# Prefix key rotation summed on VectorE from PSUM, finer state units, and two early weight scalings, in an eight-core attention and FFN kernel

## The chip, the cores and the metric

The program runs on 8 cores of one Trainium2 chip, every core with its own part of the work and no exchange between them. The time is the device time of the slowest core, in microseconds (us). Engines are written as the profile does: PE is TensorE, DVE is VectorE, ACT is ScalarE, POOL is GpSimd, SP is SyncE, which only issues transfers here.

## The reference, cut to what matters

```python
x = x + attn(layernorm(x))     # x: (2, 2048, 512)
x = x + ffn(layernorm(x))

# attn: H=16 query heads, HKV=4 key/value heads, DH=128, chunked linear attention
q = rope(x @ wq.T); k = rope(x @ wk.T); v = x @ wv.T
# per chunk i, state kv (128 x 128 per head):
scores  = (q_i @ k_i.T) * diag
o       = scores @ v_i + (q_i * q_dec) @ kv
kv      = blk * kv + (k_i * k_dec).T @ v_i
...
# rope(x) = x * cos + rot * sin, rot = concat([-x2, x1])

# ffn: 4-bit weights, w = (q - 7.5) * scale, plus a rank-16 LoRA, relu between
y1 = x1 @ w_up + b_up + x1 @ w_up_lora_a @ w_up_lora_b
y2 = relu(y1) @ w_down + b_down + relu(y1) @ w_down_lora_a @ w_down_lora_b
```

## The kernel before, in words

A core owns 512 tokens (4 chunks of 128) of one sequence and first works through the 12 chunks in front of them, the prefix, only to form the recurrent state. All products are fp32 made of three passes on PE: every operand is split into a high part (a cast, mostly on ACT) and a low part (full minus high, on DVE or POOL), and `split_product` (L191 to L196) multiplies low by high, high by low and high by high. The order of every engine's instructions is written out by hand, engine by engine; engines meet only in semaphores. Instructions of an engine run in that order.

A prefix chunk n passes these stations. DVE takes the LayerNorm statistics (`statistics`, L913 to L921), ACT the root, and DVE (`norm_scale`, L930 to L943) or POOL (its own `norm_scale`, L1489 to L1495) makes scale and shift; ACT normalizes (L1250); PE transposes (`transpose_x`, L623); ACT and DVE split the transposed chunk (L1272, L966, `low_of_transposed`). PE multiplies it by the key weights (`keys`, into `bank_k`, for chunk 1 into `bank_st0`) and the value weights (`values`, into `bank_v`). DVE rotates the keys (`rotate_keys`, L990 to L992: the cosine product to SBUF, two sine products to `rot`), POOL adds the two (`add_keys`, L1501), ACT and DVE split the sum (L1277, L1000, `low_keys`). ACT copies the values to SBUF (L1287); POOL multiplies them by each head's decay (`decay_values`, L1519), ACT and DVE split that (L1294, L1005, `low_decayed`). At last PE adds k times v into four PSUM banks, one for each key head g (`state_sums`).

The order on PE for chunk n is keys(n), transpose_x(n+1), values(n), state_sums(n-1). keys(n) waits until chunk n-1 is rotated out of the bank and until the low part of x(n) is there. The decayed values are handled in halves of two key heads each, `HALVES = ((2, 3), (0, 1))`: `vd[0]` for heads 2 and 3, `vd[1]` for 0 and 1. decay_values(n, u) may overwrite a half as soon as state_sums(n-1) has read it. In early chunks some heads' decay has died out, so head 0 and most of head 1 are missing there and the products are 384 columns wide up to chunk 7, 512 after it.

The head of the program is bound to transfers: eight weight pieces (4 for keys, 4 for values) arrive one by one, each is split before PE may use it (`high_weight` L1259 or L950, `low_weight` L955 or L1482; which engine makes the low part is in `LOW_ON_DVE`).

In the FFN, DVE prepares the 4-bit weights: `whole_weight(i)` scales a tile (L1083, only for tiles from `POOL_TILES` = 6 on, the first six are scaled by POOL) and adds the LoRA product from PSUM (L1087); PE's lora_product(i), issued six steps ahead, waits until whole_weight(i-2) has freed its bank. hidden(m) on ACT, high_hidden(m) on DVE (L1098) and low_hidden(m) on POOL (L1552) split the activations.

## Time and profile before

| | before |
|---|---|
| median of 3 runs | 369.51 us (367.23 to 369.6) |
| profiled execution | 367.93 us |
| its span on the slowest core | 366.1 us (cores 364.5 to 366.1) |
| granted TensorE clock, mean | 0.990 to 0.992 on all cores |
| PE busy | 353.5 us, 97% |
| DVE, ACT, POOL busy | 269.0, 187.2, 252.9 us |

The span runs from the first to the last instruction of a core. Busy is the union of an engine's instructions; the ends of matmuls are modelled, so a small idle of PE is shown about 0.17 us shorter than it is from start to start.

### The profile page before, as it was taken

The page shows a single profiled execution, that of the slowest core. Times are in us where ns is not written, and L with a number is a line of the kernel's source. Part 1 is how long each engine was busy: PE and PEld are TensorE (multiplying, and loading weights), DVE is VectorE, ACT ScalarE, POOL GpSimd, SP SyncE. Part 2 cuts the span into 40 slices and gives each one's busy share as a digit, 9 for nine tenths or more (in the row PEclk, how much of TensorE's full clock was granted, in tenths as well). Part 3 has the DMA queues.
Part 4 walks back from the last instruction along what each step waited for, and adds up shares of the span by engine and source line. Part 5 has one row for each costly group of instructions (what it writes and reads, how often), then busy time and mean ns, then how long its engine had stood idle before and what let it go on. Part 6 is the DMA issues. An engine that isn't in the chain of part 4 may idle for free.

```text
span 366.1 us, 5190 instructions; the slowest of 8 cores (364.5 to 366.1 us)
## 1 busy us (share of the span) xinstructions
PE 353.5 (97%) x1744; PEld 298.5 (82%) x1744; DVE 269.0 (73%) x450; ACT 187.2 (51%) x320; POOL 252.9 (69%) x206
## 2 busy tenths in 40 slices
PE   7898999999999999999999999999999999999995
PEld 5687888888778878888888888888898888888884
DVE  5888768877879993987566466536969997889812
ACT  4555646556567866867545564454655324231310
POOL 1456867788888874966643765564368999999950
PEclk9999999999999999989999999999999999999999
DMA  7994000001000440742053434499537899798503
GB/s 178 288 326 150 2 2 0 0 2 57 2 1 0 81 121 0 195 152 65 23 144 88 115 57 88 135 184 210 105 74 155 186 246 180 188 157 196 59 0 115
DMA packets 23641, 39.60 MB, mean 108 GB/s; under 512 B 3136, under 2 KB 5952, under 8 KB 23616
## 3 DMA queue, kind: packets, MB, share of 16 engines
q1 hardware_dynamic: 23616, 39.28, 45.2%
q8 instruction: 14, 0.23, 0.3%
q14 instruction: 11, 0.09, 0.1%
HBM read 38.22 MB, written 1.05 MB: 107 GB/s over the span
## 4 chain that ended last, share of the span: by engine, by line
PE 80%; DVE 7%; POOL 5%; issue 2%; DMA 2%; ACT 2%; SPq 1%; DVEq 0%; POOLq 0%
PE bank_st L194 13%; PE bank_st L196 13%; PE bank_st L195 13%; PE bank_tr L719 4%; PE bank_k L194 4%; PE bank_k L196 4%; PE bank_k L195 4%; PE bank_v L196 3%; PE bank_v L194 3%; PE bank_v L195 3%; PE bank_tr L194 3%; PE bank_tr L195 3%; PE bank_tr L196 3%; POOL arena L1519 2%; DMA arena<-in_x 2%
## 5 line engine op out<-in xcount | busy, mean ns | idle before, releaser
L1482 POOL TENSOR_TENSOR w_ring_r<-w_ring,w_ring_r 128x512 fp32r<-128x512 f32 (+1 forms) x67 | 91.1, 1373 | 39.4 <-ACT w_ring_r L1259 39.0
L1519 POOL TENSOR_TENSOR arena<-arena,k_decay 128x512 f32<-128x512 f32 (+3 forms) x52 | 54.4, 1072 | 11.3 <-PE bank_st L196 10.5
L1259 ACT CAST w_ring_r<-w_ring 128x512 fp32r<-128x512 f32 (+1 forms) x71 | 41.9, 607 | 39.1 <-DVE w_ring L1087 36.9
L1083 DVE SCALAR_TENSOR_TENSOR w_ring<-arena,w_ring 128x512 f32<-128x512 int32 x26 | 36.1, 1389 | 0.0
L1294 ACT CAST arena_r<-arena 128x1024 fp32r<-128x1024 f32 (+6 forms) x30 | 25.7, 869 | 17.8 <-POOL arena L1519 17.8
L194 PE MATMUL bank_st<-xt_own_r,w_ring_r 128*128 128x512 f32 (+1 forms) x96 | 34.5, 359 | 0.0
L195 PE MATMUL bank_st<-xt_own_r,w_ring_r 128*128 128x512 f32 (+1 forms) x96 | 34.2, 356 | 0.0
L196 PE MATMUL bank_st<-xt_own_r,w_ring_r 128*128 128x512 f32 (+1 forms) x96 | 34.1, 356 | 0.0
L1005 DVE TENSOR_TENSOR arena_r<-arena,arena_r 128x1024 fp32r<-128x1024 f32 (+6 forms) x30 | 32.8, 1118 | 0.8 <-ACT arena_r L1294 0.7
L1501 POOL TENSOR_TENSOR arena<-arena,rot 128x384 f32<-128x384 f32 (+1 forms) x16 | 22.6, 1415 | 13.2 <-DVE arena_r L1005 12.7
L1533 POOL TENSOR_TENSOR rot<-rot,arena 128x512 f32<-128x512 f32 x16 | 20.7, 1295 | 13.9 <-ACT rot L1311 13.9
L1552 POOL TENSOR_TENSOR kt_own_r<-kt_own,kt_own_r 128x512 fp32r<-128x512 f32 x16 | 25.1, 1572 | 3.7 <-DVE kt_own_r L1098 3.6
L1060 DVE TENSOR_TENSOR bank_tr<-bank_tr,arena 128x512 f32<-128x512 f32 x16 | 11.2, 697 | 22.3 <-PE bank_tr L196 22.3
L194 PE MATMUL bank_st<-w_ring_r,arena_r 128*128 128x512 f32 (+1 forms) x68 | 26.5, 389 | 0.0
L196 PE MATMUL bank_st<-w_ring_r,arena_r 128*128 128x512 f32 (+1 forms) x68 | 26.3, 386 | 0.0
L195 PE MATMUL bank_st<-w_ring_r,arena_r 128*128 128x512 f32 (+1 forms) x68 | 26.2, 386 | 0.0
L1539 POOL TENSOR_TENSOR states_r<-states,states_r 16x512 fp32r<-16x512 f32 x10 | 13.6, 1365 | 17.3 <-ACT states_r L1335 16.9
L194 PE MATMUL bank_st<-arena_r 128*128 128x512 f32 (+3 forms) x52 | 20.4, 392 | 3.4 <-DVE arena_r L1005 1.8
L1098 DVE CAST kt_own_r<-kt_own 128x512 fp32r<-128x512 f32 x16 | 13.2, 826 | 13.9 <-ACT kt_own L1361 13.9
L1000 DVE TENSOR_TENSOR arena_r<-arena,arena_r 128x384 fp32r<-128x384 f32 (+1 forms) x15 | 14.3, 951 | 10.4 <-ACT arena_r L1277 10.4
L194 PEld LDWEIGHTS bank_st<-xt_own_r,w_ring_r 128*128 128x128 f32 x96 | 18.2, 190 | 2.9 <-issue 0.3
L196 PEld LDWEIGHTS bank_st<-xt_own_r,w_ring_r 128*128 128x128 f32 x96 | 18.2, 190 | 2.5
(175 smaller groups left out, 1016.0 us busy)
## 6 DMA issues: line engine op xcount, KB each, us to landing
w_ring<-in_w_attn SPq DMA_DIRECT2D x32, 256.0 KB, 4.5
arena<-in_w_ffn SPq DMA_DIRECT2D x32, 256.0 KB, 5.5
w_ring<-in_w_scale SPq DMA_DIRECT2D x64, 128.0 KB, 5.5
arena<-in_x SPq DMA_DIRECT2D x5, 512.0 KB, 9.3
states<-in_lora SPq DMA_DIRECT2D x10, 256.0 KB, 4.5
w_ring<-in_w_attn SPq DMA_DIRECT2D x8, 192.0 KB, 6.4
x_own<-in_x SPq DMA_DIRECT2D x2, 512.0 KB, 10.0
arena<-in_c_q_decay SPq DMA_DIRECT2D x4, 256.0 KB, 5.1
```

The source lines that it names most:

```text
L194: pe.matmul(out, ll, rh, start=first, stop=False, **how)
L195: pe.matmul(out, lh, rl, start=False, stop=False, **how)
L196: return pe.matmul(out, lh, rh, start=False, stop=last, **how)
L1005: dve.tensor_tensor(lo, full, hi.bitcast(F32), ALU.subtract).then_inc(vd_lo_ready, 1)
L1083: dve.scalar_tensor_tensor(w_full(p), stage[u % STAGES].bitcast(I32), CENTER, w_full(p), ALU.subtract, ALU.mult)\
L1259: act.copy(w_hi(p)[:, cols], w_full(p)[:, cols]).then_inc(w_hi_ready, 1)
L1294: act.copy(hi, full).then_inc(vd_hi_ready, 1)
L1482: pool.tensor_tensor(lo, full, hi.bitcast(F32), ALU.subtract).then_inc(w_lo_pool, 1)
L1501: pool.tensor_tensor(k, k, rot_b(n)[:, c0:W], ALU.add).then_inc(k_added, 1)
L1519: ins = pool.tensor_tensor(dst[:, heads, :], v, dec, ALU.mult)
L1533: pool.tensor_tensor(rot_b(hh), rot_b(hh), sin, ALU.mult).then_inc(q_rotated, 1)
L1552: pool.tensor_tensor(lo, full, hi.bitcast(F32), ALU.subtract).then_inc(h_lo_ready, 1)
```

## The change

Four things are changed together.

1. In the prefix (n < 12) `rotate_keys` makes the two sine products first, then the cosine product in place in PSUM, then adds both from PSUM and `rot` into SBUF. DVE waits for itself twice in between (`k_turned`, `k_scaled`). POOL's `add_keys` remains for the own chunks 12 to 15 alone, and its wait on `vd_lo_ready` is gone.
2. The prefix's decayed values are handled in three units, heads 2, then 3, then 0 and 1 (`PREFIX_UNITS`), on POOL, ACT, DVE and PE.
3. Chunks 2 and 3 get a transfer and a norm each; `LN_ON_POOL` now holds only the groups of chunks 6, 7 and 8, 9, so chunks 4 and 5 have their norm on DVE. The first part of the rotation tables is two chunks instead of four and is loaded behind all eight weight pieces. `LOW_ON_DVE` moves pieces 4 and 5 to POOL, pieces 3 and 6 to DVE. The order in the first chunks is rewritten.
4. In the FFN the scalings of tiles 6 and 7 (`scale_weight`) stand in front of the loop.

```diff
-LN_GROUPS = ((0,), (1,)) + tuple((n, n + 1) for n in range(2, CHUNKS, 2)) + tuple((n,) for n in range(CHUNKS, LN_CHUNKS))
-LN_ON_POOL = (3, 4, 5)
+LN_GROUPS = ((0,), (1,), (2,), (3,)) + tuple((n, n + 1) for n in range(4, CHUNKS, 2)) + tuple((n,) for n in range(CHUNKS, LN_CHUNKS))
+LN_ON_POOL = (5, 6)
+PREFIX_UNITS = ((2,), (3,), (0, 1))
+SCALED_FIRST = 2
-    LOW_ON_DVE = (0, 1, 4, 5, 7)
+    LOW_ON_DVE = (0, 1, 3, 6, 7)
...
             src, dst, other = halves(key_bank(n)[:, :]), halves(k_tok[n % 2][2]), halves(rot_b(n))
-            dve.tensor_tensor(dst, src, table(cos_tok, heads, 2), ALU.mult)
             dve.scalar_tensor_tensor(other[:, :, 0, :], src[:, :, 1, :], -1.0, table(sin_tok, heads), ALU.mult, ALU.mult)
-            dve.tensor_tensor(other[:, :, 1, :], src[:, :, 0, :], table(sin_tok, heads), ALU.mult).then_inc(k_rotated, 1)
+            turned = dve.tensor_tensor(other[:, :, 1, :], src[:, :, 0, :], table(sin_tok, heads), ALU.mult)
+            if n >= PRE_CHUNKS:
+                dve.tensor_tensor(dst, src, table(cos_tok, heads, 2), ALU.mult).then_inc(k_rotated, 1)
+                return
+            turned.then_inc(k_turned, 1)
+            dve.wait_ge(k_turned, n + 1)
+            dve.tensor_tensor(src, src, table(cos_tok, heads, 2), ALU.mult).then_inc(k_scaled, 1)
+            dve.wait_ge(k_scaled, n + 1)
+            dve.tensor_tensor(k_tok[n % 2][2][:, c0:W], key_bank(n)[:, c0:W], rot_b(n)[:, c0:W], ALU.add)\
+               .then_inc(k_rotated, 1)
...
         for n in range(3, PRE_CHUNKS + 1):
-            rotate_keys(n)
-            for u in range(2):
-                low_decayed(n - 1, u)
+            if n == PRE_CHUNKS:
+                rotate_keys(n)
+            low_decayed(n - 1, 0)
+            low_decayed(n - 1, 1)
+            if n < PRE_CHUNKS:
+                rotate_keys(n)
+            low_decayed(n - 1, 2)
             low_of_transposed(("x", n + 1))
             if n == PRE_CHUNKS:
                 low_of_transposed(("k", n))
-            low_keys(n)
...
+            low_keys(n)
...
+        for i in range(POOL_TILES, FFN_AHEAD + SCALED_FIRST):
+            scale_weight(i)
         for i, (side, m) in enumerate(STEPS):
             if side == "up":
                 high_hidden(m)
             if i + FFN_AHEAD < len(FFN_PIECES):
+                if i >= SCALED_FIRST:
+                    scale_weight(i + FFN_AHEAD)
                 whole_weight(i + FFN_AHEAD)
...
         for n in range(2, CHUNKS):
-            if 2 < n <= PRE_CHUNKS:
-                pool.wait_ge(vd_lo_ready, 2 * (n - 1) + 1)
-            add_keys(n)
+            if n >= PRE_CHUNKS:
+                add_keys(n)
             if n < CHUNKS - 1:
-                for u in range(2):
-                    decay_values(n, u)
+                for i in range(len(units(n))):
+                    decay_values(n, i)
```

DVE before, from the rotation of chunk 3 to the next: the low parts of chunk 2's values, of x(4), of the keys, and the late weight columns.

```order
L990 TENSOR_TENSOR arena<-bank_k,arena 128x384
L991 SCALAR_TENSOR_TENSOR rot<-bank_k,arena 128x3x64
L992 TENSOR_TENSOR rot<-bank_k,arena 128x3x64
L1005 TENSOR_TENSOR arena_r<-arena,arena_r 128x1024
L1005 TENSOR_TENSOR arena_r<-arena,arena_r 128x256
L966 TENSOR_TENSOR arena_r<-bank_tr,arena_r 128x512
L1000 TENSOR_TENSOR arena_r<-arena,arena_r 128x384
L1145 TENSOR_TENSOR w_ring_r<-w_ring,w_ring_r 128x8x128
```

DVE after, the same stretch with the end of chunk 4's norm ahead of it.

```order
L965 TENSOR_SCALAR ln_nmr<-ln_mv,ln_rstd 128x1 x2
L1037 TENSOR_TENSOR arena_r<-arena,arena_r 128x512 x2
L1012 SCALAR_TENSOR_TENSOR rot<-bank_k,arena 128x3x64
L1013 TENSOR_TENSOR rot<-bank_k,arena 128x3x64
L1020 TENSOR_TENSOR bank_k<-bank_k,arena 128x384
L1022 TENSOR_TENSOR arena<-bank_k,rot 128x384
L1037 TENSOR_TENSOR arena_r<-arena,arena_r 128x256
L988 TENSOR_TENSOR arena_r<-bank_tr,arena_r 128x512
L1186 TENSOR_TENSOR w_ring_r<-w_ring,w_ring_r 128x8x128
L935 BN_STATS ln_stats<-arena 128x6 x2
L938 BN_AGGR ln_mv<-ln_stats 128x2 x2
L1031 TENSOR_TENSOR arena_r<-arena,arena_r 128x384
```

The two wide low parts now stand ahead of the rotation, the rotation has a fourth instruction, and the low keys stand last, behind the late columns and two statistics.

DVE before at the start of the FFN loop: the last norm's tail tiles (tile 4 and 5 whole, the low parts of x1), then the loop.

```order
L1087 TENSOR_TENSOR w_ring<-bank_v,w_ring 128x512
L1098 CAST kt_own_r<-kt_own 128x512
L1083 SCALAR_TENSOR_TENSOR w_ring<-arena,w_ring 128x512
L1087 TENSOR_TENSOR w_ring<-bank_k,w_ring 128x512
L1098 CAST kt_own_r<-kt_own 128x512
L1083 SCALAR_TENSOR_TENSOR w_ring<-arena,w_ring 128x512
L1087 TENSOR_TENSOR w_ring<-bank_v,w_ring 128x512
```

DVE after, the same place.

```order
L1121 TENSOR_TENSOR w_ring<-bank_v,w_ring 128x512
L1113 SCALAR_TENSOR_TENSOR w_ring<-arena,w_ring 128x512 x2
L1132 CAST kt_own_r<-kt_own 128x512
L1121 TENSOR_TENSOR w_ring<-bank_k,w_ring 128x512
L1132 CAST kt_own_r<-kt_own 128x512
L1121 TENSOR_TENSOR w_ring<-bank_v,w_ring 128x512
```

Both scalings have moved ahead of the first cast of hidden activations; from tile 8 on the order is the old one.

## Rows read from the trace of the kernel before

**Rows 1.** Stretches: us, then busy us of PE, PEld, DVE, ACT, POOL; clock; DMA.

```profile
9.00:45.00 36.00, 31.86 (x175) 28.14 (x174) 29.58 (x66) 19.41 (x36) 23.25 (x28) 1.00 0.63 196
45.00:66.00 21.00, 20.22 (x114) 18.46 (x113) 15.96 (x30) 11.34 (x20) 14.44 (x16) 1.00 0.01 2
66.00:110.00 44.00, 43.52 (x205) 35.24 (x205) 35.44 (x70) 25.78 (x41) 36.99 (x30) 1.00 0.05 13
...
140.00:160.00 20.00, 20.00 (x88) 16.72 (x87) 15.37 (x25) 14.39 (x26) 15.33 (x12) 0.92 0.49 137
160.00:180.00 20.00, 20.00 (x95) 16.96 (x94) 14.26 (x22) 12.56 (x23) 13.52 (x11) 0.94 0.19 62
```

**Rows 2.** Timeline of PE: start us, us long, and in brackets the idle time before.

```profile
13.35 0.45 PE L194 MATMUL bank_v<-w_ring_r,arena_r 128*128 128x384 f32 x1 [1.48 <-DVE w_ring_r L955]
...
28.05 0.34 PE L196 MATMUL bank_v<-w_ring_r,arena_r 128*128 128x384 f32 x1
29.65 0.50 PE L194 MATMUL bank_st<-arena_r 128*128 128x512 f32 x1 [1.26 <-DVE arena_r L1000]
...
43.63 0.47 PE L194 MATMUL bank_st<-arena_r 128*128 128x512 f32 x1 [0.87 <-DVE arena_r L1005]
...
50.58 0.47 PE L194 MATMUL bank_st<-arena_r 128*128 128x512 f32 x1 [0.36 <-DVE arena_r L1005]
...
64.37 0.47 PE L194 MATMUL bank_st<-arena_r 128*128 128x512 f32 x1 [0.40 <-DVE arena_r L1005]
...
97.52 0.47 PE L194 MATMUL bank_st<-arena_r 128*128 128x512 f32 x1 [0.19 <-DVE arena_r L1005]
...
108.10 0.66 PE L632 MATMUL bank_tr<-ident,arena 128*128 128x128 f32 x4 [0.29 <-POOL arena L1501]
...
280.07 0.47 PE L769 MATMUL bank_v<-states_r 128*128 128x256 f32 x2 [0.82 <-DVE w_ring L1087]
```

**Rows 3.** DVE's groups by shape: count, busy us, mean ns, idle before them.

```profile
L990 DVE TENSOR_TENSOR arena<-bank_k,arena 128x512 f32<-128x512 f32 x8 | 5.5, 685 | 1.0 <-PE bank_k L196 0.8
L1037 DVE TENSOR_TENSOR bank_k<-bank_k,rot 128x512 f32<-128x512 f32 x6 | 4.2, 695 | 1.0 <-POOL rot L1533 1.0
L990 DVE TENSOR_TENSOR arena<-bank_k,arena 128x384 f32<-128x384 f32 x7 | 3.8, 544 | 2.4 <-PE bank_k L196 2.4
L991 DVE SCALAR_TENSOR_TENSOR rot<-bank_k,arena 128x192 f32<-128x192 f32 x7 | 2.4, 346 | 0.0
```

**Rows 4.** Timeline of DVE in the prefix: start us, us long.

```profile
13.68 0.55 DVE L990 TENSOR_TENSOR arena<-bank_k,arena 128x384 f32<-128x384 f32 x1
...
14.68 0.97 DVE L955 TENSOR_TENSOR w_ring_r<-w_ring,w_ring_r 128x384 fp32r<-128x384 f32 x1
...
18.42 0.17 DVE L930 RECIPROCAL ln_r<-ln_std 128x2 f32<-128x2 f32 x1
...
19.98 0.55 DVE L1000 TENSOR_TENSOR arena_r<-arena,arena_r 128x384 fp32r<-128x384 f32 x1
...
45.43 1.43 DVE L1000 TENSOR_TENSOR arena_r<-arena,arena_r 128x384 fp32r<-128x384 f32 x1 [1.01 <-ACT arena_r L1277]
```

**Rows 5.** Timeline of POOL in the prefix.

```profile
45.41 2.92 POOL L1519 TENSOR_TENSOR arena<-arena,k_decay 128x512 f32<-128x512 f32 x3 [0.55 <-PE bank_st L196]
...
105.85 2.20 POOL L1501 TENSOR_TENSOR arena<-arena,rot 128x512 f32<-128x512 f32 x1 [1.75 <-DVE arena_r L1005]
```

**Rows 6.** Timeline of DVE at the start of the FFN loop.

```profile
272.39 0.68 DVE L1087 TENSOR_TENSOR w_ring<-bank_v,w_ring 128x512 f32<-128x512 f32 x1
275.04 0.43 DVE L1098 CAST kt_own_r<-kt_own 128x512 fp32r<-128x512 f32 x1 [1.97 <-ACT kt_own L1361]
...
277.44 1.77 DVE L1083 SCALAR_TENSOR_TENSOR w_ring<-arena,w_ring 128x512 f32<-128x512 int32 x1
279.24 0.69 DVE L1087 TENSOR_TENSOR w_ring<-bank_v,w_ring 128x512 f32<-128x512 f32 x1
```

**Rows 7.** SP's queue: the transfer of tile 7, its start and issue time.

```profile
255.30 0.53 SPq L506 DMA_DIRECT2D arena<-in_w_ffn  x1
```

More of the change, by code:

```diff
@@ L459, in program, with units, unit_of, units_until @@
         for w, j in ((w_ring_r, 0), (w_ring_r, 1), (w_ring, 1)))
-    def live_vd(n, u):
-        return DH * next(h for h in range(2 * GROUP) if h % GROUP >= first_live[n][HALVES[u][h // GROUP]])
+    def units(n):
+        return PREFIX_UNITS if n < PRE_CHUNKS else HALVES
+    def unit_of(n, g):
+        return next(i for i, unit in enumerate(units(n)) if g in unit)
+    def units_until(n, i=-1):
+        return sum(len(units(m)) for m in range(n)) + range(len(units(n)))[i] + 1
+    def unit_vd(n, i):
+        unit = units(n)[i]
+        live = [(g % 2 * GROUP + first_live[n][g]) * DH for g in unit if first_live[n][g] < GROUP]
+        return vd[0 if unit[0] in HALVES[0] else 1], slice(live[0], (unit[-1] % 2 + 1) * W)
     def q_slot(hh):
@@ L540, in load_tok_tables @@
         def load_tok_tables(i):
-            chunks = slice(0, 4) if i == 0 else slice(4, CHUNKS)
+            chunks = slice(0, 2) if i == 0 else slice(2, CHUNKS)
             cols = slice(chunks.start * HALF, chunks.stop * HALF)
@@ L568, in _ @@
         sp.dma_start(b_up, dram["b_up"]).then_inc(ffn_tables_loaded, 16)
-        for i in range(5, ln_group_of(PRE_CHUNKS)):
+        for i in range(6, ln_group_of(PRE_CHUNKS)):
             load_x(i)
@@ L659, in values, with state_sums @@
             project_by_token(bank_v, n, KT).then_inc(vproj_ready, 1)
-        def state_sums(n, halves=(0, 1)):
+        def state_sums(n, groups=HALF_ORDER):
             pe.wait_ge(k_lo_ready, n + 1)
             k_hi, k_lo, _ = k_tok[n % 2]
-            for u in halves:
-                pe.wait_ge(vd_lo_ready, 2 * n + u + 1)
+            for i, unit in enumerate(units(n)):
+                if unit[0] not in groups:
+                    continue
+                pe.wait_ge(vd_lo_ready, units_until(n, i))
                 if n >= PRE_CHUNKS:
-                    pe.wait_ge(sum_decayed, (n - PRE_CHUNKS) * HKV + 2 * u + 2)
-                for g in HALVES[u]:
+                    pe.wait_ge(sum_decayed, (n - PRE_CHUNKS) * HKV + HALF_ORDER.index(unit[-1]) + 1)
+                for g in unit:
                     if first_live[n][g] == GROUP:
@@ L843, in _ @@
         transpose_x(2)
-        state_sums(0, (0,))
+        state_sums(0, HALVES[0])
         keys(2)
-        state_sums(0, (1,))
+        state_sums(0, HALVES[1])
+        values(2)
         transpose_x(3)
-        values(2)
         state_sums(1)
@@ L1145, in _ @@
                 dve.tensor_tensor(late_lo, late_full, late_hi.bitcast(F32), ALU.subtract).then_inc(late_lo_ready, 1)
+                statistics(5)
             if n + 4 < CHUNKS:
@@ L1274, in high_keys @@
         def high_keys(n):
-            act.wait_ge(k_added, n + 1)
+            if n < PRE_CHUNKS:
+                act.wait_ge(k_rotated, n + 1)
+            else:
+                act.wait_ge(k_added, n - PRE_CHUNKS + 1)
             hi, _, full = (t[:, live_col(n):W] for t in k_tok[n % 2])
@@ L1507, in decay_values @@
                 pool.wait_ge(decays_loaded, 32)
+            unit = units(n)[i]
             if n >= 1:
-                pool.wait_ge(sum_ready, 2 * (n - 1) + u + 1)
-            dst = vd[u][2].rearrange("p (h e) -> p h e", e=DH)
-            for g in HALVES[u]:
+                pool.wait_ge(sum_ready, units_until(n - 1, unit_of(n - 1, unit[-1])))
+            dst = (vd[0] if unit[0] in HALVES[0] else vd[1])[2].rearrange("p (h e) -> p h e", e=DH)
+            for g in unit:
                 live = GROUP - first_live[n][g]
```

136 lines of the change are left out of this document (77 added, 59 removed).

## The prediction

> **What bounds the kernel now.** I read the page's busy shares first: PE is busy for 353.5 of 366.1 us, so nothing but PE's gaps can be won, and those at its head, its end and a few in between. The chain that ended last says the same, with 80% of it on PE. Next the PE timeline, for every place where PE waited [rows 2]. From 9 us, where the first projection begins, the waits are 1.48 us at the value weights (with a shorter one behind it), 1.26 at the state sums of chunk 1, 0.87, 0.36 and 0.40 at those of chunks 3, 4 and 6, 0.19 at those of chunk 10, 0.29 at the first transpose of keys, and 0.82 in the FFN. By starts a wait is some 0.17 us longer than its bracket: 28.05 to 29.65 is 1.60, where matmuls of 384 columns else follow every 0.17, so 1.43 in place of 1.26. Last the windows [rows 1], for how much room the engine that gets the new work has: DVE is busy for 29.58 of 36 us, then 15.96 of 21, then 35.44 of 44.
>
> In chunks 3 to 6 the wait is a loop: PE frees a half of the decayed values, POOL multiplies (three instructions, 2.92 us) [rows 5], ACT and DVE split, and PE wants it 4.5 us later, after keys, transpose and values.
>
> **Rotation with the sum on DVE.** Before, a rotation of 384 columns takes DVE 13.68 to 14.68, 1.00 us of steps [rows 4]. After, the two sine products cost a step of 0.27 and a whole 0.35, since the next instruction waits for their end; the product in PSUM a whole 0.54; the sum, with one operand in PSUM as the query's sum has (695 ns for 512 columns), a step of 0.47; and two waits on itself some 0.04 each [rows 3]. That is 1.71, so +0.71 for each of chunks 0 to 7. For 512 columns the same count gives 2.1 against 1.27, +0.84 for chunks 8 to 11. In all DVE gets 5.7 + 3.4 = 9.1 us. The price of a product written to PSUM is not seen for 384 columns; 0.69 for 512 bounds it above and 0.35 for 192 below, and I take L990's 0.54. POOL loses twelve additions; the first of those that stay lasts 2.20 beside DVE's low values [rows 5]. None of it lies on PE's chain in itself: what counts is when the low keys and the low x come.
>
> **Three units.** The first unit is one POOL instruction (about 1.0), one ACT cast (0.6), one DVE subtraction (0.6) instead of two of each, and POOL may begin one head earlier, 0.7 us. The first state sum could thus start some 2 us sooner than it does, which is more than any of the waits of chunks 3, 4 and 6. DVE pays about 0.06 per chunk for the added instruction.
>
> **Norms.** Chunks 4 and 5 cost DVE 18.42 to 19.98, 1.56 us [rows 4], plus 0.2 for the variance; chunks 2 and 3 apart cost 0.9 more than together. So +2.7 of DVE before 45 us, and 2.4 less of POOL.
>
> **What this does to DVE's row of work.** In 9 to 45 us it has 6.4 us free [rows 1]; it gets 5 rotations (3.6), 2.7 of norms and 0.3 of units, 6.6. So here it becomes the bound, while in 45 to 66 it gets some 2.4 for 5.0 free, and in 66 to 110 some 3.7 for 8.6. I followed the new order by hand with the durations of the rows, against the old starts:
> - Value weights: the low part of piece 4 comes from POOL at about 12.1 instead of from DVE behind the norm, piece 5 at 13.1. The second keys start at 15.6 instead of 16.5, -0.9.
> - keys(2): rotation 0 (1.7), the statistics and the norm of chunk 2 now stand in one row on DVE, and transpose 2 comes at 20.7 instead of 21.1. keys(2) starts at 23.15 instead of 23.27. The 0.9 is nearly used up.
> - Chunk 1: statistics 3, rotation 1, norm 3, two low parts and the low keys run on DVE from 23.4 to 28.9 with no gap; the sums of chunk 1 start at 28.95 (29.65 before), but their third unit is behind rotation 2 and ends at 31.0. keys(3) at 31.4, as before.
> - Chunk 2: low x(3), two statistics, low keys and the paired norm end at 35.2, then two low parts and rotation 3 to 38.1, low x(4) at 39.1. keys(4) starts at 39.15 against 37.97: +1.2. This is the price of the norm on DVE.
> - Chunks 4 to 7: the late columns (2.06 beside POOL) and statistics end at 42.1. The sums of chunk 3 start without the 0.87 wait but hang for 0.8 on the third unit behind rotation 4: keys(5) +1.1, keys(6) +0.5, keys(7) 0, and then, with the 0.40 wait gone as well, keys(8) at 65.6 against 66.2: -0.6.
>
> **Chunks 8 to 12.** The 0.19 wait (0.35 by starts) at 97.52 is a low part of 1024 columns that stood for 3.06 us beside POOL; its first two units now come before the rotation. Gone, -0.35. At 108.10 PE waits for POOL's addition, which waited until 105.85 for the low values [rows 5]; that wait is removed and rotation 12 stays as it was, so -0.3, since the addition and DVE's low values now meet. From there to the FFN nothing is changed.
>
> **FFN.** DVE has nothing to do from 273.07 to 275.04 [rows 6], and tile 7, the later of the two, was sent for at 255.3 [rows 7], 17.8 us earlier, so both scalings fit there at 0.7 each (1.3 if POOL's subtraction runs beside). The scaling at 277.44 (1.77) leaves the path, tile 7 is whole at 278.0 instead of 279.93, and PE, which asks at 279.1, no longer waits. -0.98 by starts. The next one, lora_product 10 at 282.3, has tile 8 at 281.5. If DVE's gap were gone, the two scalings would delay the first cast by up to 1.4 and give the gain back. The tail after 345 us is not touched.
>
> **The sum.** -0.6 - 0.35 - 0.3 - 0.98 = -2.2 us. Against the profiled execution of 367.93 that is 365.7. Its span is 366.1, 1.8 of the time lies around it. The median shown is 1.6 above it, two runs at 369.5 and one at 367.2, below it. Scaled to the median, 367.3; as a new set may have more of the lower runs, I take 366.8.
>
> **Where a page speaks against it.** The row: the low keys of 384 columns last 0.55 us alone (19.98) and 1.43 beside POOL's decays (45.43) [rows 4]. The Trainium skill, "SBUF — State Buffer", "Who interferes with whom": a VectorE instruction with two SBUF inputs and a GpSimd instruction that reads SBUF exclude each other, and the one that starts first holds the shared port until it is done. By that rule the sum with one operand in PSUM costs DVE nothing extra, but every low part cut in two can be blocked once more; the case worked out from rows is the slower rival below. The trace agrees on the first half: no DVE row with a PSUM operand is stretched (695 ns against 685).
>
> **Rivals.**
> 1. DVE keeps up everywhere and every wait goes. For it: POOL is idle much more in the first 45 us, so no low part is stretched, and my row there is without slack only by a few tenths. Against: 6.6 us of new work for 6.4 free. It gives -0.9 at the head, then all brackets from 29.65 on, 1.26 + 0.87 + 0.36 + 0.40 + 0.19 + 0.29 + 0.82 = 4.2, and 7 times 0.16: -6.2. 361.7 for the profiled time, 363.3 for the median.
> 2. Slower: DVE is the bound through all of chunks 0 to 7, because each chunk's added low part is blocked by POOL once more, 1.43 - 0.55 = 0.88. DVE's busy time in 9 to 66 was 45.5; with 5.7 + 2.7 + 0.5 it is 54.4 of 57, with 8 times 0.88 it is 61.4, 4.4 over. It decides from 2.6 us of added blocking on. Less the 1.6 of the later terms: +2.8, 370.7 and 372.3. Against: POOL loses the addition that stretched the low values before.
> 3. The clock takes the gain. PE is granted 0.92 and 0.94 of the 2.4 GHz level in 140 to 180 us, after 60 us without a gap [rows 1]; this costs 20 x 0.08 + 20 x 0.06 = 2.8. If PE is without gaps earlier and the lower grants last as long again, the sum is +0.6: 368.5, 370.1.
> 4. The change doesn't do what it says: tiles 6 and 7 are not there at 273, and only the prefix's -1.2 remains, 368.3 for the median. The transfers speak against it.
>
> **How the numbers follow.** Forecast 0.52, rival 1 0.22, rival 2 0.10, rival 3 0.12, rival 4 0.04. The forecast's own range is 1.6 us to each side: five rotations whose step may be 0.2 longer give 1.0, and a stretched low part or two 0.9. The range goes from rival 1's 363.3, a little below, to 370.4, which holds rivals 3 and 4 and leaves out most of rival 2. About 1% is what a measurement of this kernel can tell from no change, 3.7 us. Faster by more than that: rival 1 and the edge of the forecast, 0.24. Slower: most of rival 2, 0.08. The rest, 0.68, within 1%.
>
> **What would show it.** Right: in the changed kernel's PE timeline the keys of chunk 4 start later than 37.97 with PE waiting on the low x of DVE, DVE has hardly any idle between 15 and 45 us, the waits at the state sums of chunks 5 to 7 and at 97 and 280 are gone, POOL's busy time falls by 10 us or more. Wrong: keys(4) starts before 37 (then rival 1), DVE's idle in 45 to 66 is below 1 us (rival 2), or the windows after 100 us show grants under 0.9 or for more than 40 us (rival 3).

## The result, and the profile after

The changed kernel takes 371.5 us in the median (370.85 to 373.33), the kernel before, run beside it, 368.97. The ratio is 1.0095, with a 95% interval of 1.0066 to 1.0124: slower, by 2.5 us between the medians and by 3.5 us by the ratio, where the prediction said 2.2 us less. The profiled executions, 371.47 against 367.93, also lie 3.5 apart. Here and in the experiments, executions in which some cores were granted a lower clock over much of the run (one of the changed kernel: half of the cores at 0.83, 411 us) are left out.

The table gives the steps between milestones on PE, each the median of the eight cores of one profiled execution. "keys n" is the first matmul of the keys of chunk n, "transpose k" the first transpose of chunk 12's keys, "FFN 1, 2" are the products at which [rows 2] showed the wait of 0.82 (277.42 and 280.07 on core 0 of before). Medians do not add exactly: the steps make +3.3, and the median span of the cores rose by 3.6.

| from, to | before | after | difference | forecast |
|---|---|---|---|---|
| start to keys 1 | 16.25 | 16.67 | +0.42 | -0.9 |
| keys 1 to keys 4 | 21.5 | 24.05 | +2.6 | +2.1 |
| keys 4 to keys 8 | 28.4 | 27.25 | -1.2 | -1.8 |
| keys 8 to keys 12 | 33.95 | 37.8 | **+3.8** | **-0.35** |
| keys 12 to transpose k | 7.75 | 7.46 | -0.3 | -0.3 |
| transpose k to FFN 1 | 169.3 | 168.3 | -1.0 | 0 |
| FFN 1 to FFN 2 | 2.66 | 1.67 | -1.0 | -0.98 |

The windows of core 0 of the changed kernel, with the columns of [rows 1]:

```profile
9.00:45.00 36.00, 31.38 (x166) 26.46 (x166) 31.91 (x81) 20.64 (x42) 15.49 (x17) 1.00 0.64 197
45.00:66.00 21.00, 20.17 (x116) 18.75 (x115) 20.11 (x40) 11.78 (x22) 11.52 (x16) 1.00 0.00 1
66.00:110.00 44.00, 40.72 (x189) 32.46 (x189) 42.07 (x78) 24.17 (x41) 29.51 (x23) 1.00 0.04 13
140.00:160.00 20.00, 19.61 (x88) 15.84 (x87) 13.56 (x22) 14.10 (x26) 12.48 (x11) 1.00 0.31 89
160.00:180.00 20.00, 19.60 (x99) 16.25 (x98) 16.31 (x27) 13.76 (x25) 13.65 (x12) 1.00 0.46 117
```

DVE had 8.6 us free of 44 in the third stretch and now has 1.9, though only 3.4 us of rotation were added there. PE, 43.52 before, is down to 40.72. The last two stretches are granted 1.00 where before had 0.92 and 0.94, on unchanged work; the -1.0 from transpose k to FFN 1 is in that part of the program, and is not the change's doing (see the clock, below).

PE's waits, where [rows 2] had those of before:

```profile
13.23 0.41 PE L197 MATMUL bank_v<-w_ring_r,arena_r 128*128 128x384 f32 x1 [0.28 <-POOL w_ring_r L1545]
...
32.25 0.33 PE L197 MATMUL bank_st<-arena_r 128*128 128x128 f32 x1 [0.71 <-DVE arena_r L1037]
...
40.23 0.38 PE L197 MATMUL bank_st<-arena_r 128*128 128x256 f32 x1 [0.83 <-DVE arena_r L1037]
...
47.93 0.39 PE L197 MATMUL bank_st<-arena_r 128*128 128x256 f32 x1 [0.83 <-DVE arena_r L1037]
...
85.24 0.33 PE L197 MATMUL bank_st<-arena_r 128*128 128x128 f32 x1 [1.25 <-DVE arena_r L1037]
...
94.08 0.39 PE L197 MATMUL bank_st<-arena_r 128*128 128x256 f32 x1 [0.26 <-DVE arena_r L1037]
...
104.30 0.50 PE L197 MATMUL bank_st<-arena_r 128*128 128x512 f32 x1 [1.65 <-DVE arena_r L1037]
```

Each of the last six is one and the same thing: the state sums of the third unit (heads 0 and 1, so the first matmul has 128, 256 or 512 columns) wait for its low part, L1037, which stands behind the rotation. DVE over one such round, where before [rows 4] had a rotation of 384 columns; the first line is an early pair of low parts, for comparison:

```profile
28.11 1.28 DVE L1037 TENSOR_TENSOR arena_r<-arena,arena_r 128x512 fp32r<-128x512 f32 x2
...
83.75 1.43 DVE L1037 TENSOR_TENSOR arena_r<-arena,arena_r 128x640 fp32r<-128x640 f32 x1
85.10 0.68 DVE L988 TENSOR_TENSOR arena_r<-bank_tr,arena_r 128x512 fp32r<-128x512 f32 x1
...
87.21 0.68 DVE L1031 TENSOR_TENSOR arena_r<-arena,arena_r 128x512 fp32r<-128x512 f32 x1
87.81 3.23 DVE L1037 TENSOR_TENSOR arena_r<-arena,arena_r 128x512 fp32r<-128x512 f32 x2
90.96 0.41 DVE L1012 SCALAR_TENSOR_TENSOR rot<-bank_k,arena 128x256 f32<-128x256 f32 x1
91.29 0.41 DVE L1013 TENSOR_TENSOR rot<-bank_k,arena 128x256 f32<-128x256 f32 x1
91.73 0.70 DVE L1020 TENSOR_TENSOR bank_k<-bank_k,arena 128x512 f32<-128x512 f32 x1
92.47 0.69 DVE L1022 TENSOR_TENSOR arena<-bank_k,rot 128x512 f32<-128x512 f32 x1
93.08 0.95 DVE L1037 TENSOR_TENSOR arena_r<-arena,arena_r 128x768 fp32r<-128x768 f32 x1
```

No line of the round has an idle bracket. The rotation takes 2.12 us, from 90.96 to 93.08, as costed. Its two new steps by shape, against [rows 3] (count, busy us, mean ns):

```profile
L1020 DVE TENSOR_TENSOR bank_k<-bank_k,arena 128x384 f32<-128x384 f32 x7 | 4.0, 567 | 0.2
L1022 DVE TENSOR_TENSOR arena<-bank_k,rot 128x384 f32<-128x384 f32 x7 | 3.9, 557 | 0.2
L1020 DVE TENSOR_TENSOR bank_k<-bank_k,arena 128x512 f32<-128x512 f32 x4 | 2.8, 700 | 0.1
L1022 DVE TENSOR_TENSOR arena<-bank_k,rot 128x512 f32<-128x512 f32 x4 | 2.8, 692 | 0.1
```

The pair of low parts of 512 columns takes 3.23 at 87.81; the one at 28.11, with GpSimd quiet, takes 1.28. POOL beside it, where [rows 5] stood:

```profile
83.46 2.62 POOL L1583 TENSOR_TENSOR arena<-arena,k_decay 128x512 f32<-128x512 f32 x2 [2.30 <-PE bank_st L199]
86.67 2.12 POOL L1583 TENSOR_TENSOR arena<-arena,k_decay 128x256 f32<-128x256 f32 x2 [0.59 <-PE bank_st L199]
88.75 1.73 POOL L1545 TENSOR_TENSOR w_ring_r<-w_ring,w_ring_r 128x512 fp32r<-128x512 f32 x1
93.29 5.16 POOL L1583 TENSOR_TENSOR arena<-arena,k_decay 128x512 f32<-128x512 f32 x4 [2.80 <-PE bank_st L199]
```

The 2.12 are the third unit's decays. They wait for PE's late sums at 85.24, and with the low weight behind them they fill 86.67 to 90.48, beside DVE's pair (87.81 to 91.04). So this is a **ring**: a late low part of the third unit, late sums on PE, late decays on POOL, DVE's pair blocked by decays and low weight, a late rotation, a late low part. At the same time POOL is idle 2.3 to 2.8 us per round, while DVE rotates from PSUM.

The FFN, against [rows 6]: both scalings stand in DVE's gap (tile 7, sent for early in [rows 7], is there), and the wait of 0.82 is gone.

```profile
277.12 1.79 DVE L1113 SCALAR_TENSOR_TENSOR w_ring<-arena,w_ring 128x512 f32<-128x512 int32 x2
279.18 0.43 DVE L1132 CAST kt_own_r<-kt_own 128x512 fp32r<-128x512 f32 x1 [0.26 <-ACT kt_own L1413]
279.52 0.68 DVE L1121 TENSOR_TENSOR w_ring<-bank_k,w_ring 128x512 f32<-128x512 f32 x1
280.81 0.45 DVE L1132 CAST kt_own_r<-kt_own 128x512 fp32r<-128x512 f32 x1 [0.60 <-ACT kt_own L1413]
281.18 0.68 DVE L1121 TENSOR_TENSOR w_ring<-bank_v,w_ring 128x512 f32<-128x512 f32 x1
```

### The profile page after: what moved, and what is told of

The parts are those of the page before. It is cut to its first block, busy times and chain, and to the rows that moved or that the text cites. A ratio compares the mean times of both kernels' runs of the same rounds, so it can differ in the third digit from the quotient of the medians.

```text
span 369.7 us, 5228 instructions; the slowest of 8 cores (367.4 to 369.7 us)
## 1 busy us (share of the span) xinstructions
PE 354.5 (96%) x1744; PEld 297.7 (81%) x1744; DVE 285.9 (77%) x486; ACT 189.2 (51%) x334; POOL 236.8 (64%) x190
## 3 DMA queue, kind: packets, MB, share of 16 engines
HBM read 38.22 MB, written 1.05 MB: 106 GB/s over the span
## 4 chain that ended last, share of the span: by engine, by line
PE 68%; DVE 22%; issue 3%; ACT 2%; DMA 2%; POOL 1%; SPq 1%; DVEq 0%; POOLq 0%
PE bank_st L197 12%; PE bank_st L199 12%; PE bank_st L198 12%; DVE arena_r L1037 7%; PE bank_tr L738 4%; PE bank_tr L197 3%; PE bank_tr L198 3%; PE bank_tr L199 3%; PE bank_v L197 3%; PE bank_k L197 2%; PE bank_v L199 2%; PE bank_v L198 2%; PE bank_k L199 2%; PE bank_k L198 2%; DMA w_ring<-in_w_attn 2%
## 5 line engine op out<-in xcount | busy, mean ns | idle before, releaser
L1545 POOL TENSOR_TENSOR w_ring_r<-w_ring,w_ring_r 128x512 fp32r<-128x512 f32 (+1 forms) x67 | 92.6, 1397 | 38.5 <-ACT w_ring_r L1306 38.1
L1583 POOL TENSOR_TENSOR arena<-arena,k_decay 128x512 f32<-128x512 f32 (+3 forms) x52 | 56.8, 1118 | 43.7 <-PE bank_st L199 39.5
L1037 DVE TENSOR_TENSOR arena_r<-arena,arena_r 128x512 fp32r<-128x512 f32 (+6 forms) x42 | 44.4, 1079 | 0.7 <-ACT arena_r L1345 0.6
L1113 DVE SCALAR_TENSOR_TENSOR w_ring<-arena,w_ring 128x512 f32<-128x512 int32 x26 | 34.8, 1343 | 0.5 <-DMA w_ring<-in_w_scale 0.4
L1345 ACT CAST arena_r<-arena 128x512 fp32r<-128x512 f32 (+6 forms) x42 | 27.7, 672 | 14.6 <-POOL arena L1583 14.3
L1616 POOL TENSOR_TENSOR kt_own_r<-kt_own,kt_own_r 128x512 fp32r<-128x512 f32 x16 | 24.3, 1520 | 3.7 <-DVE kt_own_r L1132 3.6
L197 PEld LDWEIGHTS bank_st<-xt_own_r,w_ring_r 128*128 128x128 f32 x96 | 18.1, 189 | 2.9 <-issue 0.3
L199 PEld LDWEIGHTS bank_st<-xt_own_r,w_ring_r 128*128 128x128 f32 x96 | 18.1, 188 | 2.5
L198 PEld LDWEIGHTS bank_st<-xt_own_r,w_ring_r 128*128 128x128 f32 x96 | 18.1, 189 | 2.4
L197 PE MATMUL bank_v<-w_ring_r,arena_r 128*128 128x384 f32 (+1 forms) x48 | 18.4, 384 | 1.6 <-POOL w_ring_r L1545 1.6
```

The lines of the kernel that those rows point to most:

```text
L197: pe.matmul(out, ll, rh, start=first, stop=False, **how)
L198: pe.matmul(out, lh, rl, start=False, stop=False, **how)
L199: return pe.matmul(out, lh, rh, start=False, stop=last, **how)
L1037: dve.tensor_tensor(lo, full, hi.bitcast(F32), ALU.subtract).then_inc(vd_lo_ready, 1)
L1113: dve.scalar_tensor_tensor(w_full(p), stage[u % STAGES].bitcast(I32), CENTER, w_full(p), ALU.subtract, ALU.mult)\
L1345: act.copy(hi, full).then_inc(vd_hi_ready, 1)
```

## Experiments

Each time is a median, with the ratio to the runs of the kernel before in the same set and its 95% interval. The kernel before took 366.7 to 367.2 us in these sets, 368.3 in that of `d1` and `d2`, so kernels of different sets are compared by their ratios. "k8 to k12" is the step from keys 8 to keys 12 as in the table above.

**The FFN scalings alone.**

```diff
         whole_weight(5)
+        for i in range(POOL_TILES, FFN_AHEAD + SCALED_FIRST):
+            scale_weight(i)
```

> The kernel before, with only the two FFN scalings (tiles 6 and 7) ahead of the loop. Theory: this term of the prediction holds by itself, -0.98 us: the step from the first to the second product of the FFN is 1.67 instead of 2.66, and the median is about 368.0 against 368.97. Rival: the gain is given back in the loop behind it (the third scaling now late), 0 by the end.

366.46 us, ratio 0.9983 (0.9963 to 1.0003). The FFN step is 1.67 instead of 2.66. The term is right to 0.01 us where it is made; the ratio is -0.6 us, and its interval contains both -1.0 and no difference.

**GpSimd adds the prefix keys again.** The product with the cosine goes to SBUF, and DVE's rotation ends with it; units, norms and DVE's order stay changed. On GpSimd the additions stand ahead of each chunk's decays, that of chunk 1 between its decays.

```diff
+ADD_FROM = 0
...
-            if n >= PRE_CHUNKS:
+            if n >= ADD_FROM:
                 dve.tensor_tensor(dst, src, table(cos_tok, heads, 2), ALU.mult).then_inc(k_rotated, 1)
                 return
```

> The changed kernel, but the rotated products go to SBUF and GpSimd adds them for all chunks, as before; three units, norm 4, FFN stay. Theory (VectorE's longer rotation is the bound; 0.71 and 0.84 us for each of 12 chunks, 9.1 in all): the keys of chunk 12, at 105.7 in the median of the cores of the changed kernel and 100.1 before, come at 101 to 102, total about -4, some 367.5. Rival (the split low parts behind GpSimd are the bound): GpSimd's twelve additions block VectorE more, keys of chunk 12 not before 105, total 371 or more.

367.4 us, ratio 0.9996 (0.9976 to 1.0015). k8 to k12 is 34.55, keys 12 at 101.1. Taking the sum off DVE takes 3.2 us of the 3.8 lost in chunks 8 to 11 away; since GpSimd's work is changed with it, this run alone does not say which of the two does it. Keys 2 to keys 3 got longer here (10.6 us against 8.9), with PE waiting 2.5 for the transposes of chunk 3: ScalarE stood 3.45 us for the decays of chunk 1, which GpSimd had behind its addition of chunk 1, and normalized chunk 3 only after them. That is the doing of this kernel's own order, and hides part of what it gains.

**Chunks 8 to 11 as before.**

```diff
+ADD_FROM = 8
...
-        return PREFIX_UNITS if n < PRE_CHUNKS else HALVES
+        return PREFIX_UNITS if n < ADD_FROM - 1 else HALVES
...
-            if n == PRE_CHUNKS:
+            if n >= ADD_FROM:
                 rotate_keys(n)
             low_decayed(n - 1, 0)
             low_decayed(n - 1, 1)
-            if n < PRE_CHUNKS:
+            if n < ADD_FROM:
                 rotate_keys(n)
```

The place of the low keys, GpSimd's additions and its wait for the first low part are those of before there too.

> The changed kernel, but chunks 8 to 11 have the rotation, the two halves and the order of before; chunks 0 to 7, norms and FFN stay as changed. Theory: the loss between the keys of chunk 8 and of chunk 12 (37.8 us in the median of the cores against 33.9 before) is made by these chunks' own new form: it falls back to about 34, total -3.8, some 367.7. Rival: it is made by what runs beside them (GpSimd's low weights, VectorE already late from chunks 0 to 7): at most 1 us comes back, 370.5.

367.33 us, ratio 0.9994 (0.9978 to 1.001). k8 to k12 is 34.0: the theory. Neither VectorE being late from the chunks before nor GpSimd's low weights alone, which stay where they are, make the loss.

**The root of chunk 1 first.**

```diff
-        high_weight(4)
         root(1)
+        high_weight(4)
```

> The changed kernel, with ScalarE's square root for the norm of chunk 1 ahead of the high part of weight piece 4 instead of behind it. Theory: piece 4 lands at 11.6 and holds the root back by about 1 us, so the keys of chunk 1 start some 0.7 earlier (16.67 in the median to about 16.0), and since VectorE is the bound in chunks 1 to 5 this is carried to chunk 4 and on: total -0.7, 370.8. Rival: VectorE's row of chunk 1 takes it up, keys of chunk 4 as in the changed kernel (40.7), total 0; and the first values wait longer, because the high part of piece 4 comes 0.1 later.

371.65 us, ratio 1.0114 (1.0083 to 1.0145). Keys 1 at 16.66, keys 4 at 40.70: the rival. (Kernels with this head start keys 1 at 15.8 to 16.7, so of the start this is weak evidence; keys 1 to keys 4 is unchanged.) DVE's reciprocal no longer waits for piece 4, and nothing follows, because PE is held at the values by the low parts of pieces 4 and 5 (0.86 and 0.52 us on core 0).

**GpSimd's low weights.** The first try put them at the head of the next round.

```diff
+            if 8 <= n < 12:
+                low_weight(2 * KT + n - 8)
             if n >= PRE_CHUNKS:
                 add_keys(n)
...
-            if 7 <= n < 11:
-                low_weight(2 * KT + n - 7)
```

> The changed kernel, but GpSimd's four low weights of chunks 7 to 10 stand at the head of the next chunk, ahead of the decays, where it was idle 2.3 to 2.8 us while VectorE rotates from PSUM. Theory (VectorE is the bound in chunks 8 to 11 because its pair of low parts, 3.23 us instead of 1.28, stands blocked by decays and the low weight of 1.7): the pair falls to 2.3 or less, keys 8 to keys 12 from 37.8 us to 34.5 to 35.5, total -2.5 to -3.3, some 368.5. Rival (the longer rotation alone, with the decays): the pair stays near 3, at most 1 us comes back, 371.

370.84 us, ratio 1.0094 (1.0059 to 1.0128), k8 to k12 37.8. It decides nothing: GpSimd's instructions stand in the same order as in the changed kernel, since nothing lies between the end of one round and the head of the next. It is a repetition of the changed kernel. The second one holds them back with a wait (the diff is against the first try).

```diff
             if 8 <= n < 12:
+                pool.wait_ge(vd_lo_ready, units_until(n - 1, 1))
                 low_weight(2 * KT + n - 8)
```

> The changed kernel, with GpSimd's four low weights held back until VectorE has made its pair of low parts of that chunk, so that they run beside the rotation from PSUM (the run before this one left GpSimd's order as it was and did not test this). Theory (in the changed kernel a ring of third unit's sums, GpSimd's decays and low weight, VectorE's blocked pair, rotation, third unit sets the pace of chunks 8 to 11): the pair falls from 3.23 us to about 2, the ring is 1 us shorter in each of 3 or 4 chunks, keys 8 to keys 12 from 37.8 us to about 35, total -2.5 to -3, some 368.5. Rival (only the rotation's length and place count): within 0.7 us of the changed kernel's 371.5.

367.14 us, ratio 0.9998 (0.9978 to 1.0019). k8 to k12 is **33.7**, 4.1 us less than in the changed kernel and a little less than before, and less than the 35 of the theory. No work was added, removed or split differently; GpSimd waits once in each of four chunks, so that its low weight, and the decays behind it, start later. DVE and POOL of this kernel in the round that was shown above:

```profile
85.55 1.44 DVE L1031 TENSOR_TENSOR arena_r<-arena,arena_r 128x512 fp32r<-128x512 f32 x1
86.91 1.28 DVE L1037 TENSOR_TENSOR arena_r<-arena,arena_r 128x512 fp32r<-128x512 f32 x2
88.11 0.41 DVE L1012 SCALAR_TENSOR_TENSOR rot<-bank_k,arena 128x256 f32<-128x256 f32 x1
...
90.23 0.95 DVE L1037 TENSOR_TENSOR arena_r<-arena,arena_r 128x768 fp32r<-128x768 f32 x1
```

```profile
88.27 1.30 POOL L1545 TENSOR_TENSOR w_ring_r<-w_ring,w_ring_r 128x512 fp32r<-128x512 f32 x1 [1.83 <-DVE arena_r L1037]
91.15 4.56 POOL L1583 TENSOR_TENSOR arena<-arena,k_decay 128x512 f32<-128x512 f32 x4 [1.58 <-PE bank_st L199]
```

The pair is 1.28 instead of 3.23, and the low weight itself 1.30 instead of 1.73, since it runs beside a rotation. The groups of low parts by shape say how large the blocking is. First the changed kernel, then this one (count, busy us, mean ns, from 68 to 106 us):

```profile
L1037 DVE TENSOR_TENSOR arena_r<-arena,arena_r 128x512 fp32r<-128x512 f32 x9 | 12.7, 1449 | 0.0
```

```profile
L1037 DVE TENSOR_TENSOR arena_r<-arena,arena_r 128x512 fp32r<-128x512 f32 x10 | 8.4, 869 | 0.0
```

The window of the third stretch of this kernel is a warning about busy shares:

```profile
66.00:110.00 44.00, 43.85 (x207) 35.77 (x206) 42.07 (x82) 26.00 (x45) 28.04 (x25) 1.00 0.04 13
```

DVE is busy for the same 42.07 us of 44 as in the changed kernel, and PE, which waited there, is full. The low keys are now the ones that are stretched (1.44 us at 85.55, 0.68 in the changed kernel), where no state sum waits for them. The Trainium skill, "SBUF — State Buffer", "Who interferes with whom", has the rule behind both blocks: a VectorE instruction with two SBUF inputs and a GpSimd instruction that reads SBUF shut each other out. The rows agree: the pair, with two SBUF inputs, takes 1.28 or 3.23 us, while the product and the sum of the rotation, with one operand in PSUM, take 0.70 and 0.69 us with the low weight beside them (88.89 and 89.62) as without.

**The third unit ahead of the rotation**, in chunks 2 to 11.

```diff
             low_decayed(n - 1, 1)
+            low_decayed(n - 1, 2)
             if n < PRE_CHUNKS:
                 rotate_keys(n)
-            low_decayed(n - 1, 2)
```

> The changed kernel, but VectorE makes the third unit's low part (of the values of the chunk before) ahead of the rotation of chunks 2 to 11 instead of behind it. Theory (VectorE's row is full, so a wait only changes its place): the waits of 0.8 us at the third unit's state sums go, but the low x and the low keys come as late as before; keys of chunk 8 at 67.5 to 68 (67.95 in the changed kernel) and of chunk 12 at 105 to 106, total within 0.7 us of 371.5. Rival (the place behind the rotation is the whole fault): every wait at the third unit goes, 2.3 us by chunk 8 and 3.6 more by chunk 12, 366.

367.22 us, ratio 1.0007 (0.9987 to 1.0026). k8 to k12 is 34.7. The theory, a full row in which a wait only changes place, fell there: 3.1 of the 3.8 us went with the place alone. In chunks 1 to 5 it holds in part: keys 2 to keys 5 gained 1.2 us of the 2.4 that the three waits at the third unit make, and waits of 0.58, 0.60 and 0.80 for the low x took their place on core 0.

**The norm of chunks 4 and 5 on GpSimd**, behind its decays of chunk 2.

```diff
-LN_ON_POOL = (5, 6)
+LN_ON_POOL = (4, 5, 6)
```

> The changed kernel, but the norm of chunks 4 and 5 is GpSimd's, behind its decays of chunk 2; statistics stay on VectorE. Theory (the norm's 1.65 us on VectorE lie on the path, since it has no gap from 23 to 42 us): keys of chunk 3 to keys of chunk 4 from 7.98 us to about 6.6, as before; total -1.3, 370.2. Rival (the norm now comes too late, because GpSimd works on it behind 3 decays and ScalarE waits for it): keys 4 no earlier than 40.7, total 371.5 or more.

369.61 us, ratio 1.0067 (1.0045 to 1.0089). Keys 3 to keys 4 is 6.72 instead of 7.98: -1.3 as expected, and it stays to the end. k8 to k12 is 37.8, untouched.

**The two together**, the third unit ahead and the norm on GpSimd.

> The changed kernel with both repairs that gained: the third unit's low part ahead of the rotation, and the norm of chunks 4 and 5 on GpSimd. Theory (they are terms of different places): keys 3 to keys 4 from 7.51 us to about 6.6, the rest as with the third unit alone; total 366.3, against before 0.998. Rival (the norm only frees VectorE for a wait that has already gone): 367.2, as with the third unit alone, 1.001.

365.94 us, ratio 0.9966 (0.9944 to 0.9989). Keys 3 to keys 4 is 6.87, 0.64 less than with the third unit alone, half of the norm's 1.3. Keys 4 to keys 5 gives 0.2 more.

**The rotation alone in the kernel before**, ahead of both halves' low parts.

```diff
+            turned.then_inc(k_turned, 1)
+            dve.wait_ge(k_turned, n + 1)
+            dve.tensor_tensor(src, src, table(cos_tok, heads, 2), ALU.mult).then_inc(k_scaled, 1)
+            dve.wait_ge(k_scaled, n + 1)
+            dve.tensor_tensor(k_tok[n % 2][2][:, c0:W], key_bank(n)[:, c0:W], rot_b(n)[:, c0:W], ALU.add)\
+               .then_inc(k_rotated, 1)
...
-            add_keys(n)
+            if n >= PRE_CHUNKS:
+                add_keys(n)
```

> The kernel before with only the rotation changed: the product with the cosine into PSUM and the sum on VectorE for chunks 0 to 11, no addition on GpSimd there; two halves, norms, order, head and FFN as before. Theory (the rotation stands ahead of both low parts that the state sums wait for, 0.71 and 0.84 us longer in each chunk, where before there was a wait of 0.2 to 0.9 already): keys 4 to keys 8 from 28.4 us to 30 or 31, keys 8 to keys 12 from 33.9 to 36 or 37, total +3 to +5. Rival (GpSimd, free of 12 additions, ends its decays that much earlier and blocks less, so that VectorE has the time back): both stretches within 0.5 us of before, total within 1 us of it.

371.26 us, ratio 1.012 (1.0079 to 1.0161): the theory in the total. Keys 4 to keys 8 is 29.3 and k8 to k12 35.7, a little under its 30 and 36; keys 1 to keys 4 adds 1.7. Every round has its wait at the first state sums, as these of core 0:

```profile
52.47 0.47 PE L194 MATMUL bank_st<-arena_r 128*128 128x512 f32 x1 [0.61 <-DVE arena_r L1015]
59.65 0.47 PE L194 MATMUL bank_st<-arena_r 128*128 128x512 f32 x1 [0.60 <-DVE arena_r L1015]
67.03 0.47 PE L194 MATMUL bank_st<-arena_r 128*128 128x512 f32 x1 [0.58 <-DVE arena_r L1015]
75.48 0.47 PE L194 MATMUL bank_st<-arena_r 128*128 128x512 f32 x1 [0.33 <-DVE arena_r L1015]
```

From 66 to 110 us DVE is busy for only 35.23 of 44 us, with 8.8 us free: room on the engine did not keep its longer work off PE's path.

**The same, with the rotation behind both low parts.** Rotation 2 is moved behind the low keys of chunk 1 as well.

```diff
-            rotate_keys(n)
+            if n == PRE_CHUNKS:
+                rotate_keys(n)
             for u in range(2):
                 low_decayed(n - 1, u)
+            if n < PRE_CHUNKS:
+                rotate_keys(n)
```

> The kernel before with VectorE's longer rotation alone (as in the run c3_rotation_alone, which came out at 371.8), but with the rotation of chunks 2 to 11 behind both low parts of the values instead of ahead of them. Theory (what the rotation costs is decided by what it stands ahead of, not by its 0.71 and 0.84 us): the wait of 0.5 to 0.9 us ahead of every state sum goes; keys 4 to keys 12 from 66.0 us to 62.5 or less, total 368 or less. Rival (the length is the price wherever it stands, the wait moves to the low x behind it): keys 4 to keys 12 above 65, total above 370.5.

372.45 us, ratio 1.01 (1.0063 to 1.0136). The theory fell, and the total is the rival's, though not every step. k8 to k12 is 35.8 (35.7 before this edit), and PE waits 0.4 to 0.65 for the low x behind the rotation instead. Keys 4 to keys 8 gained 1.05 us (28.3), but keys 2 to keys 3 lost 1.3, with a wait of 1.39 on core 0 for a low part of chunk 1's values; keys 4 to keys 12 is 64.1, between theory and rival.

**Three units in the kernel before**, with the FFN scalings, and GpSimd adding all keys.

```diff
+THREE = range(3, 7)
...
-            rotate_keys(n)
-            for u in range(2):
-                low_decayed(n - 1, u)
+            if n - 1 in THREE:
+                low_decayed(n - 1, 0)
+                low_decayed(n - 1, 1)
+                rotate_keys(n)
+                low_decayed(n - 1, 2)
+            else:
+                rotate_keys(n)
+                for u in range(2):
+                    low_decayed(n - 1, u)
```

> The kernel before with the two FFN scalings ahead (as in e1_ffn_alone) and, for the values of chunks 3 to 6 alone, three units with the rotation between the second and the third; GpSimd adds all keys, rotation, norms and head are those of before. Theory (three units take away the 0.87, 0.36 and 0.40 waits where VectorE has room): keys 4 to keys 8 from 28.4 us to about 26.7, with the FFN's 1.0 in all -2.7 against before, ratio 0.993. Rival (the units gain only with the sum on VectorE): keys 4 to keys 8 not under 28, ratio 0.997 as by the FFN alone.

365.02 us, ratio **0.9952** (0.993 to 0.9975), 1.95 us less than before. Keys 4 to keys 8 is 26.95 instead of 28.4. Of the waits of 0.87, 0.36 and 0.40 in [rows 2], one of 0.23 is left on core 0 (at 44.50). The third unit stands behind the rotation here too, the short one of before.

**Chunks 2 to 7 instead of 3 to 6.**

```diff
-THREE = range(3, 7)
+THREE = range(2, 8)
```

> The kernel before with the FFN scalings ahead and three units for the values of chunks 2 to 7 instead of 3 to 6 (GpSimd adds all keys). Theory (the waits left where the units end go too): keys 7 to keys 9 from 15.0 us to 14.6, keys 3 to keys 4 as before at 6.5; total 364.6, ratio 0.994. Rival (the added instruction in chunk 3, where VectorE also has the late columns, costs what chunk 8 gains): 365.0, as with 3 to 6.

366.48 us, ratio 0.9989 (0.9968 to 1.001). Neither: keys 3 to keys 5 gained 0.5, but keys 8 to keys 10 went from 16.6 to 17.6. The trace of core 0 has the pair of low parts of chunk 7, now ahead of the rotation, at 2.57 us, and PE waiting 0.57 at 78.78 for a low part of chunk 8's values. That the one makes the other was not tested.

**All three repairs of the changed kernel**: the low weights held back, the third unit ahead, the norm on GpSimd.

> The changed kernel with three repairs: GpSimd's four low weights held back to the rotation, the third unit's low part ahead of the rotation, and the norm of chunks 4 and 5 on GpSimd. Theory (in chunks 8 to 11 the low weights and the third unit's place are two handles on one ring, so they do not add; in chunks 1 to 5 the place and the norm are terms of their own): keys 8 to keys 12 from 37.8 us to 33.7 to 34.3, not 30; keys 2 to keys 8 from 44.1 to 41.1 as with the place and the norm; total 365.0 to 365.6, ratio 0.995 to 0.996. Rival (the terms are separate everywhere): keys 8 to keys 12 under 33, total under 364.

367.24 us, ratio 0.9971 (0.9948 to 0.9994), where 0.995 to 0.996 was expected. k8 to k12 is 34.6: the repairs do not add there, they are handles on one ring.

**Each only where it gained** (the diff is against `d1_all_repairs`).

```diff
-            low_decayed(n - 1, 2)
+            if n < 8:
+                low_decayed(n - 1, 2)
             if n < PRE_CHUNKS:
                 rotate_keys(n)
+            if n >= 8:
+                low_decayed(n - 1, 2)
```

> The changed kernel with the three repairs, each only where it gained by itself: the third unit's low part ahead of the rotation in chunks 2 to 7 and behind it, as changed, from chunk 8 on; the low weights held back to the rotation; the norm of chunks 4 and 5 on GpSimd. Theory (the gate alone gave 33.7 us from keys 8 to keys 12, with the third unit ahead as well 34.6, so the two take from each other there): 33.7 again, total 0.9 below the version with all three everywhere, ratio to before 0.9945. Rival (the difference of 0.9 was chance of which low part met which GpSimd instruction): 34.5, ratio 0.997.

365.61 us, ratio 0.9962 (0.9943 to 0.9982), k8 to k12 33.8. So with the low weights held back the third unit is better behind the rotation. This version, `h1_three_units`, `c2_third_norm4` and `d1_all_repairs` all have intervals below 1; between the four they do not decide.

## Why the prediction was wrong, step by step

- **The rotation's price** was right: 1.73 us (16.66 to 18.39 on core 0 of the changed kernel) where 1.71 was costed for 384 columns, 2.12 where 2.1 was costed for 512. The product written to PSUM takes 567 ns (L1020, 384 columns), 0.54 taken.
- **Chunks 8 to 11 are the step that failed**: -0.35 us forecast, +3.8 measured, 4.2 of the 5.7 us between forecast and result. I wrote that the first two units come before the rotation and the wait of 0.19 is gone, and asked only whether DVE had room: 3.4 us for 8.6 free. I did not ask what the third unit's place behind a rotation of 2.1 us does to the decays that wait for its sums, nor what then lies beside the pair. The waits at 85.24, 94.08 and 104.30, of 1.25, 0.26 and 1.65 us, were forecast nowhere. The runs show the ring in place of it: the wait ahead of four GpSimd instructions (-4.1) and the third unit's place (-3.1) each open it by themselves. The sum given back to GpSimd (-3.2) and the old form of these chunks (-3.8) do too, with more than one thing changed. The longer rotation as such is not enough: it is whole in the run with the wait, 33.7 us. In the kernel before, with two halves, it does cost 1.75 us in these chunks (`c3_rotation_alone`).
- **The slower rival** had one part of the cause right, low parts blocked by GpSimd, and the wrong place and size. It put 0.88 of it into each of chunks 0 to 7 and counted to 4.4; there keys 4 to keys 8 got 1.2 faster, and the blocking lay in chunks 8 to 11. I gave it 0.10, arguing that GpSimd loses the addition that stretches low values. It does; its decays and low weights took the addition's part. The sign named for this rival, less than 1 us of DVE idle in 45 to 66, is there (0.89), in a stretch that lies between keys 4 and keys 8, where the kernel got 1.2 us faster: it tells how full the row looks, not who is waited for.
- **The head** did not give its 0.9. Keys 1 start at 16.05 to 16.4 in the medians of the profiled executions of six kernels with the head of before, at 15.8 to 16.7 in eleven with the changed head: no difference that these runs can tell, and the +0.42 of the table is within that spread. I had them earlier because piece 4 is split earlier; `e4_root_first` gives no sign that the norm's chain leads there, and shows PE waiting for the low parts of pieces 4 and 5 at the values as before. What the traces do tell is keys 1 to keys 2: 7.20 in each kernel with rotation 0 and its sum ahead of the norm of chunk 2 on DVE, 6.86 in `e2_pool_adds`, 6.77 before.
- **Keys 1 to keys 4** were right in kind, +2.1 forecast, +2.6 measured: DVE without a gap, and the norm of chunks 4 and 5 on the path, 1.3 by `b3_norm4_pool` against the 1.2 said. What I left out is the third unit behind rotation 2 (0.71, given as "ends at 31.0" and then not charged).
- **Keys 4 to keys 8**: -1.8 forecast, -1.2 measured. The waits of 0.87, 0.36 and 0.40 at the first unit went; chunk 3's third unit hung for 0.83 as forecast. `h1_three_units` shows that the units earn this without the sum on DVE.
- **The wait at transpose k** (-0.3) and **the FFN** (-0.98) were right, the latter by itself too.
- **The clock.** Rival 3 priced the lower grants of [rows 1] at 2.8 us and held that they follow PE's lack of gaps. The price is wrong: the stretch from transpose k to FFN 1 takes 168.3 us at 1.00 in the changed kernel and 169.45 in `d1_all_repairs`, which is the same code there at 0.91 and 0.95: about 1.1 us. The lack of gaps is not enough either: `e1_ffn_alone`, with PE as free of gaps as before, was granted 1.00 throughout, and the kernel before itself had a grant, in the mean of the cores, of 0.991 to 0.993 in each execution of the set of `d1` and `d2`, and of 0.998 to 1.000 in the other sets of experiments. What decides it stays open. So the -1.0 of the table, forecast as 0, is luck: the kernel before happened to be profiled with the lower grants.

Without this -1.0 and without the head's +0.42 the steps make +3.9 us. `b1_low_weights_moved`, the repetition of the changed kernel, took 370.84 us where the kernel before took 366.97, both granted 1.00: also 3.9. That is the better estimate of what the change costs.
